# Attention stage of a four-block kernel: row statistics of two norms moved to ScalarE, one outer product to VectorE, fewer TensorE products

## The chip, the cores and the metric

The kernel runs on one core of a Trainium2 chip. Its engines work in parallel, each through its own queue in order: TensorE (products and transposes, shown as PE, its weight loads as PEld), VectorE (DVE), ScalarE (ACT), GpSimd (POOL) and SyncE (SP, which issues transfers). They hand over to one another by semaphores. The metric is device time of one execution in microseconds.

## The reference

The program takes a tensor `x` of 16 sequences of 512 rows and 128 columns and applies four blocks. Each adds to `x` a function of its layer norm:

```python
x = x + mixer(layernorm(x), W1, b1, W2, b2, W3, b3)        # a gated mixer
x = x + ffn(layernorm(x), w1, b1, w2, b2)                  # binarized weights, gelu
x = x + attention(layernorm(x), Wq, Wk, Wv, Wc, Ltri)
x = x + experts(layernorm(x), expert_tokens, W1, b1, ...)  # 8 experts, the best 2 of each row

def layernorm(x):
    m, v = mean(x), var(x)                                 # over the 128 columns
    return (x - m) / sqrt(v + 1e-5)

def attention(X):                                          # 16 heads of 8 columns
    Q, K, V = X @ Wq.T, X @ Wk.T, X @ Wv.T
    KV = einsum('blhd,blhe->blhde', K, V)                  # outer product of each row and head
    Y = einsum('blhd,blhde->blhe', Q, cumsum(KV, axis=1))  # running sum over the sequence
    Lm = Ltri * lower_triangle
    return einsum('hed,blhd->blhe', Lm @ Lm.T, Y) @ Wc.T
```

## The kernel before, in words

Three stages follow one another: mixer and binarized network together, then attention together with the choice of experts, then the experts. The change lies in the second.

Its unit is a sequence of 512 rows, four blocks of 128 (`T` is 4). Every engine runs `attend_route(n, v)` once per period, for n from 0 to 16, as a software pipeline: in period n, with i = n - 1, sequence i has its running sums, sequence i + 1 is normalised and projected to Q, K, V, sequence i - 1 gets its projection added to `x`, and sequence r = i - 2 is normalised for the experts and routed. The order of work in each engine's queue is written out by hand.

Two layer norms are therefore in work at once: stream 0 (the attention's norm, sequence i + 1) and stream 1 (the experts' norm, sequence r). VectorE makes their statistics, `ln_statistics` (four instructions a sequence, line 412), stream 0 at the end of a period, one ahead, and stream 1 at its start; `aggregate` (line 1588) follows. ScalarE's `seeds` (lines 938 to 945) turns the variances of both streams into a first inverse root by Ln and Exp; VectorE's `polish_start`, `polish` and `shifts` (lines 1599 to 1613) do a Newton step; ScalarE's `normalise` (line 951) applies scale and shift. TensorE then transposes (line 1077) and multiplies by the weights (line 1169).

For sequence i the four outer products of K and V (`outer_product`, line 535), 1024 columns a block, are made by GpSimd (blocks 0, 1 and 2, semaphore `k_outer`) and VectorE (block 3, `k_outer_dve`). TensorE's `running_sums` (line 1216) multiplies each with a triangle, in two halves of 512 columns; VectorE's `query` (line 1522) multiplies each half by Q, and `query_sum` (line 1531) adds up. What came before a block is the states' part: `states` (line 1204) sums K'V over the blocks ahead, `mask_states` (line 1514) keeps the heads apart, and `transpose_y` (lines 1184 and 1185) adds it while it transposes Y. `project` (line 1193) and VectorE's `add_projection` (line 1536) end a sequence.

Line 1174 transposes the queries; it is the last work of TensorE in a period, and ScalarE's copy of it (line 925) ends `copy_qkv`. For the experts, `scores` (line 1223) go to VectorE's choice of the best two, `ranks` (line 1231) counts the rows ahead of each, and GpSimd scatters rows to their experts' tables (line 745). In one period VectorE also chooses the expert that the next stage begins with (`choose_leader`, from line 1619).

Some buffers tie the engines together. The running sums use two banks, so each half waits until the query before it in that bank is done (`k_prod`). The seeds' square and the Newton step's first result lie in the same bank as the states.

Of the kernel before, what the change touches and what calls it, by code (L numbers as in the profile page):

```python
# [39 lines left out]
def build(nc, x_in, W1, b1, W2, b2, W3, b3, fw1, fb1, fw2, fb2, Wq, Wk, Wv, Wc, Ltri,  # L40
# [26 lines left out]
    with ExitStack() as ctx:  # L67
# [9 lines left out]
        before = sb("before", [P, P], BF16)  # L77
# [41 lines left out]
        aggr = sb("aggr", [P, 2, T, 2])  # L119
        logv = sb("logv", [P, 2, T])  # L120
        seed = sb("seed", [P, 2, T])
# [192 lines left out]
        ln_aggr = sem("ln_aggr")  # L314
        ln_log = sem("ln_log")
# [226 lines left out]
        def _(sp):  # L542
# [66 lines left out]
            sp.wait_ge(k_outer, 3 * (B - 1))  # L609
# [43 lines left out]
        def _(pool):  # L653
            pool.memset(ident[:, :], 0.0)
            pool.memset(tri[:, :], 1.0)
            pool.memset(ones_bf[:, :], 1.0)
            pool.memset(blockmask[:, :, :], 1.0)
# [4 lines left out]
            for u in range(3):  # L662
# [7 lines left out]
            pool.affine_select(out=before[:, :], in_=ones_bf[:, :], compare_op=ALU.is_gt, fill=0.0, base=0,  # L670
                               pattern=[[1, P]], channel_multiplier=-1)
# [56 lines left out]
            def outer(i, u, t):  # L728
                pool.wait_ge(k_qkv_copied, 5 * i + t + 1)
                if t == 0:  # L730
                    after(pool, k_cum, 8 * i - 6)
                elif t == 1:
                    after(pool, k_cum, 8 * i)
                else:
                    after(pool, k_cum, 8 * i - 2)
                outer_product(pool, u, t).then_inc(k_outer, 1)
# [117 lines left out]
        def _(act):  # L854
# [77 lines left out]
            def seeds(n, i, r):  # L932
# [4 lines left out]
                act.wait_ge(ln_aggr, n)  # L937
                act.activation(logv[:, s, :], aggr[:, s, :, 1], ACT.Ln, bias=eps[:, 0:1]).then_inc(ln_log, 1)
# [6 lines left out]
                act.activation(seedsq[:, s, :], seed[:, s, :], ACT.Square).then_inc(ln_seeded, 1)  # L945

# [14 lines left out]
            def attend_route(n, v):  # L961
# [21 lines left out]
            pipeline(act, 4, 1, attend_route)  # L983
# [88 lines left out]
        def _(pe):  # L1072
# [104 lines left out]
            def transpose_y(i, u):  # L1177
# [19 lines left out]
            def states(i, u):  # L1197
# [4 lines left out]
                for t in range(1, T):  # L1202
                    for s in range(t):
                        last = pe.matmul(sy_ps[:, (t - 1) * D:t * D], qkv[u][:, s, D:2 * D], qkv[u][:, s, 2 * D:3 * D],  # L1204
                                         start=(s == 0), stop=(s == t - 1))
                last.then_inc(k_state, 1)

            def running_sums(i, t):

                if t < 3:  # L1210
                    pe.wait_ge(k_outer, 3 * i + t + 1)
                else:
                    pe.wait_ge(k_outer_dve, i + 1)
# [186 lines left out]
        def _(dve):  # L1400
# [194 lines left out]
            def polish_start(n, i, r):  # L1595
# [3 lines left out]
                dve.scalar_tensor_tensor(resid[:, s, :], aggr[:, s, :, 1], EPS, seedsq[:, s, :], ALU.add, ALU.mult)\  # L1599
                    .then_inc(ln_resid, 1)  # L1600
# [267 lines left out]
```

## Time and profile before

| | us |
|---|---|
| median of 3 runs | 1091.43 |
| lowest and highest | 1087.53 and 1091.9 |
| profiled execution | 1089.14 |
| its span from first to last instruction | 1087.5 |
| TensorE busy (matmul) | 1038.7 |
| VectorE busy | 849.7 |
| GpSimd busy | 568.0 |
| ScalarE busy | 558.1 |

The profiled execution's own time stands 1.6 us over its span. Busy times are sums over three stages with different limits; the attention stage lies about between 183 and 443 us of the span.

### The profile page before, as it was taken

The numbers are of one execution on the slowest core, as the hardware profiler recorded it, in microseconds if no ns is written. First come the engines' busy times: TensorE is split into PE (matmuls) and PEld (weight loads), VectorE is DVE, ScalarE is ACT, GpSimd is POOL, SyncE is SP. The second block draws the span as 40 slices with busy tenths as digits, with TensorE's granted clock in tenths as the row PEclk, the third lists the DMA queues.
The fourth block names the chain that finished last, engine by engine and source line by source line (L and its number), as shares of the span: only waits on it lengthen the run. The fifth ranks groups of instructions, "written<-read, shape, count | busy, mean of one in ns | idle before, by whom it ended". The sixth has DMA issues, their size and how long they took to land.

```text
span 1087.5 us, 25592 instructions
## 1 busy us (share of the span) xinstructions
PE 1038.7 (96%) x7495; PEld 901.4 (83%) x7495; DVE 849.7 (78%) x2758; ACT 558.1 (51%) x1271; POOL 568.0 (52%) x633
## 2 busy tenths in 40 slices
PE   4999999999999999888999999999999999999994
PEld 4577776566666666787999999999999999999994
DVE  7899994999999999965677686776776776776663
ACT  4788885455455454534454454454544544544442
POOL 5333333448888887656544445445445444444343
PEclk9999999999999999998999999999999999999998
DMA  5100000011111113333432333224323323322221
GB/s 155 45 1 0 0 0 1 10 33 40 57 53 38 57 54 95 93 81 69 93 51 50 79 46 88 45 41 93 51 50 73 51 49 74 51 30 31 31 29 15
DMA packets 76434, 54.43 MB, mean 50 GB/s; under 512 B 7924, under 2 KB 70600, under 8 KB 76360
## 3 DMA queue, kind: packets, MB, share of 16 engines
q0 software_dynamic: 26176, 26.89, 14.6%
q1 hardware_dynamic: 50184, 26.66, 9.0%
q8 instruction: 34, 0.56, 0.2%
q14 instruction: 40, 0.33, 0.1%
HBM read 26.90 MB, written 26.62 MB: 49 GB/s over the span
## 4 chain that ended last, share of the span: by engine, by line
PE 80%; DVE 7%; issue 3%; ACT 3%; DMA 3%; POOL 2%; SPq 1%; DVEq 0%; POOLq 0%; ACTq 0%
PE ps L1304 11%; PE ps L1306 11%; PE ps L1305 11%; PE ps L1216 9%; PE ps L1169 4%; PE ps L1120 4%; PE ps L1329 3%; PE ps L1296 3%; PE ps L1331 3%; PE ps L1330 3%; PE ps L1297 3%; PE ps L1298 3%; PE ps L1204 2%; PE ps L1133 2%; PE ps L1077 2%
## 5 line engine op out<-in xcount | busy, mean ns | idle before, releaser
L1304 PE MATMUL ps<-g1h,wh 128*128 128x256 f32 x1072 | 314.5, 293 | 2.7 <-ACT region L1018 2.0
L1306 PE MATMUL ps<-g1h,wl 128*128 128x256 f32 x1072 | 302.4, 282 | 0.0
L1305 PE MATMUL ps<-g1l,wh 128*128 128x256 f32 x1072 | 302.0, 282 | 0.0
L792 POOL DMA_INDIRECT out_dram<-region,ids_cur x134 | 213.1, 1590 | 149.4 <-DVE region L1727 114.2
L1304 PEld LDWEIGHTS ps<-g1h,wh 128*128 128x128 f32 x1072 | 202.4, 189 | 4.2 <-issue 2.5
L1305 PEld LDWEIGHTS ps<-g1l,wh 128*128 128x128 f32 x1072 | 202.9, 189 | 0.0
L1306 PEld LDWEIGHTS ps<-g1h,wl 128*128 128x128 f32 x1072 | 202.3, 189 | 0.0
L745 POOL DMA_INDIRECT dispatched<-xrow,idx x128 | 131.3, 1026 | 50.4 <-issue 32.1
L1023 ACT ACTIVATE region<-ps,ebias 128x256 f32<-128x256 f32 x67 | 31.9, 476 | 239.9 <-PE ps L1331 239.9
L1012 ACT ACTIVATE region<-ps,ebias 128x256 f32<-128x256 f32 x268 | 112.9, 475 | 68.6 <-PE ps L1298 68.4
L1216 PE MATMUL ps<-region,tri 128*128 128x512 f32 x256 | 122.0, 599 | 2.0 <-DVE region L1522 1.5
L1714 DVE TENSOR_TENSOR g2l<-region,g2h 128x256 fp32r<-128x256 f32 x268 | 115.3, 430 | 9.3
L1714 DVE TENSOR_TENSOR g1l<-region,g1h 128x256 fp32r<-128x256 f32 x268 | 114.1, 426 | 9.3
L1018 ACT ACTIVATE region<-ps,ebias 128x256 f32<-128x256 f32 x268 | 105.2, 474 | 15.6 <-PE ps L1306 15.0
L535 POOL TENSOR_TENSOR region<-region 128x1024 f32<-128x1024 f32 x48 | 93.0, 1955 | 36.9 <-ACT region L922 36.1
L1712 DVE CAST g2h<-region 128x256 fp32r<-128x256 f32 x268 | 81.8, 305 | 14.8 <-ACT region L1018 13.4
L1522 DVE TENSOR_TENSOR region<-ps,region 128x512 f32<-128x512 f32 x128 | 85.6, 681 | 7.0 <-PE ps L1216 6.9
L1707 DVE TENSOR_TENSOR xl<-ps,xh 128x256 fp32r<-128x256 f32 x67 | 28.5, 425 | 74.6 <-ACT xh L1005 74.6
L783 POOL COPY ids_cur<-ids_mid 128x2 int32<-128x2 int32 x67 | 13.6, 202 | 130.3 <-DMA out_dram<-region,ids_cur 130.1
L1712 DVE CAST g1h<-region 128x256 fp32r<-128x256 f32 x268 | 77.6, 290 | 4.9 <-PE ps L1306 3.7
L1727 DVE COPY region<-ps 128x256 f32<-128x256 f32 x67 | 28.4, 424 | 67.8 <-PE ps L1337 63.5
L447 POOL TENSOR_TENSOR rstd<-veps,neghalf 128x4 f32<-128x4 f32 x33 | 36.2, 1097 | 80.5 <-DVE veps L438 80.4
(213 smaller groups left out, 2376.7 us busy)
## 6 DMA issues: line engine op xcount, KB each, us to landing
region<-dispatched SPq DMA_DIRECT2D x67, 132.0 KB
wraw<-in_L_ffn_W_dram POOLq DMA_DIRECT2D x24, 256.0 KB
dispatched<-padrow SPq DMA_DIRECT2D x36, 132.0 KB
xres<-in_L_attn_x_dram SPq DMA_DIRECT2D x16, 256.0 KB, 2.9
out_dram<-xres SPq DMA_DIRECT2D x16, 256.0 KB, 2.4
wraw<-in_L_ffn_W_dram POOLq DMA_DIRECT2D x6, 512.0 KB, 4.2
out_dram<-region,ids_cur POOLq DMA_INDIRECT x134, 3.3
dispatched<-xrow,idx POOLq DMA_INDIRECT x128, 2.3
```

The costliest lines, as they stand in the source:

```text
L535: return engine.tensor_tensor(kv[KV_OF[t]].rearrange("p (h e d) -> p h e d", e=HD, d=HD), k4.to_broadcast([P, NH, HD, HD]), v4.to_broadcas ...
L745: pool.indirect_dma_start(out=xdisp, out_offset=bass.IndirectOffsetOnAxis(ap=idx[u][:, k, t:t + 1], axis=0), in_=xrow[u][:, t, :], in_offs ...
L792: pool.indirect_dma_start(out=out, out_offset=bass.IndirectOffsetOnAxis(ap=ids_cur[:, s:s + 1], axis=0), in_=yout[:, s, :], in_offset=None ...
L1012: act.activation(g1f[:, c, :], l1_ps[c % 2][:, :], ACT.Gelu, bias=ebias[p][:, c:c + 1])\
L1018: act.activation(g2f[:, c, :], l2_of(g, c), ACT.Gelu, bias=ebias[p][:, EC + c:EC + c + 1])\
L1216: pe.matmul(cum_ps[half][:, :], tri[:, :], kv[KV_OF[t]][:, half * HALF:half * HALF + HALF], start=True, stop=True).then_inc(k_cum, 1)
L1304: pe.matmul(bank, wh[p][:, at2:at2 + P], g1h[:, k, :], start=(k == 0), stop=False)
L1305: pe.matmul(bank, wh[p][:, at2:at2 + P], g1l[:, k, :], start=False, stop=False)
L1306: last = pe.matmul(bank, wl[p][:, at2:at2 + P], g1h[:, k, :], start=False, stop=(k == EC - 1))
L1522: dve.tensor_tensor(prod[t % 2][:, half * HALF:half * HALF + HALF].rearrange("p (h e d) -> p h e d", e=HD, d=HD), cum_ps[half][:, :].rearr ...
L1712: dve.tensor_copy(gh[:, c, :], gf[:, c, :]).then_inc(hi, 1)
L1714: dve.tensor_tensor(gl[:, c, :], gf[:, c, :], gh[:, c, :].bitcast(F32), ALU.subtract).then_inc(lo, 1)
```

## The change

ScalarE now makes the statistics of both streams. `sum_rows` is an ACTIVATE of a block of 128 columns that also sums its rows, `minus_means` divides by -128, and `sum_squares` squares the rows with the negative mean as bias and sums these. They are put between ScalarE's copies by `statistics(at)`: at -1 ahead of the copies, at 0 to 3 behind the copy of that block of Q, K and V, at 4 behind the copy of the transposed queries. Stream 0's are made for the sequence of the next period, stream 1's likewise, for the sequence whose projection was added in this period. `eventual` is the variance with the small constant added. VectorE loses statistics and aggregation inside the loop (the last two sequences keep them in `tail_norm`), makes the third block's outer product, and adds the projection ahead of the third query.

TensorE transposes Y in its transpose mode and then adds the states' part; the states' six products become three with a repeated operand of 384, 256 and 128 columns; the ranks' fourteen become four with ones and one with a triangle of -1. Left out below: the declarations, the new triangle's setup on GpSimd, the waits of SyncE, the outer-product counts that change with them, and the tail's numbering.

```diff
             def outer(i, u, t):
                 pool.wait_ge(k_qkv_copied, 5 * i + t + 1)
...
                 if live(i):
                     outer(i, u, 1)
-                    outer(i, u, 2)
...
-            def copy_qkv(i, u):
-                after(act, k_outer, 3 * (i - 1))
+            def copy_qkv(i, u, between):
+                after(act, k_outer, 2 * (i - 1))
+                after(act, k_outer_dve, 2 * (i - 1))
                 after(act, k_prod, 2 * T * (i - 1))
...
                         act.activation(qT[u], q_ps[(u + t) % 2][:, :], ACT.Copy).then_inc(k_qkv_copied, 1)
+                    between(t)
...
-                act.wait_ge(ln_aggr, n)
-                act.activation(logv[:, s, :], aggr[:, s, :, 1], ACT.Ln, bias=eps[:, 0:1]).then_inc(ln_log, 1)
+                for v in streams:
+                    act.wait_ge(st_square[v], (i, r + 1)[v])
+                act.activation(logv[:, s, :], squares[:, s, :], ACT.Ln, bias=eps[:, 0:1], scale=1.0 / D).then_inc(ln_log, 1)
+                act.activation(eventual[:, s, :], squares[:, s, :], ACT.Identity, bias=eps[:, 0:1], scale=1.0 / D)
...
+            def sum_rows(v, k, m, t, ready):
+
+                if t == 0:
+                    wait_apart(act, consts, ready)
+                last = act.activation(unused[:, v, t, :], x_of(m)[:, t, :], ACT.Copy, accum_out=rowsum[:, v, t:t + 1])
+                if t == T - 1:
+                    last.then_inc(st_sum[v], 1)
+
+            def minus_means(v, k):
+                act.wait_ge(st_sum[v], k)
+                act.activation(minus_mean[:, v, :], rowsum[:, v, :], ACT.Copy, scale=-1.0 / D).then_inc(st_mean[v], 1)
+
+            def sum_squares(v, k, m, t):
+                if t == 0:
+                    wait_apart(act, consts, (st_mean[v], k))
+                last = act.activation(unused[:, v, t, :], x_of(m)[:, t, :], ACT.Square, bias=minus_mean[:, v, t:t + 1],
+                                      accum_out=squares[:, v, t:t + 1])
+                if t == T - 1:
+                    last.then_inc(st_square[v], 1)
...
+                def statistics(at):
+                    if live(i + 2):
+                        k, m = i + 2, i + 2
+                        if at == -1:
+                            for t in range(T):
+                                sum_rows(0, k, m, t, (f_x, B))
+                        if at == 0:
+                            minus_means(0, k)
+                        if at in (0, 1):
+                            sum_squares(0, k, m, 2 * at)
+                            sum_squares(0, k, m, 2 * at + 1)
+                    if live(i - 1) and not (isinstance(i, int) and i - 1 > B - 3):
+                        k, m = i, i - 1
+                        if at in (2, 3):
+                            sum_rows(1, k, m, 2 * at - 4, (k_x, k))
+                            sum_rows(1, k, m, 2 * at - 3, (k_x, k))
+                        if at == 4:
+                            minus_means(1, k)
+                            for t in range(T):
+                                sum_squares(1, k, m, t)
+
+                statistics(-1)
                 if live(i + 1):
-                    copy_qkv(i + 1, 1 - u)
+                    copy_qkv(i + 1, 1 - u, statistics)
+                else:
+                    for at in range(T + 1):
+                        statistics(at)
...
                     o = yT_ps[:, t * P:t * P + P]
+                    last = pe.matmul(o, yat[u][:, t, :], ident[:, :], start=True, stop=(t == 0), is_transpose=True)
                     if t > 0:
-                        pe.matmul(o, smask[u][:, t - 1, :], qT[u][:, t * P:t * P + P], start=True, stop=False)
-                    last = pe.matmul(o, yat[u][:, t, :], ident[:, :], start=(t == 0), stop=True)
+                        last = pe.matmul(o, smask[u][:, t - 1, :], qT[u][:, t * P:t * P + P], start=False, stop=True)
...
-                for t in range(1, T):
-                    for s in range(t):
-                        last = pe.matmul(sy_ps[:, (t - 1) * D:t * D], qkv[u][:, s, D:2 * D], qkv[u][:, s, 2 * D:3 * D],
-                                         start=(s == 0), stop=(s == t - 1))
+                for s in range(T - 1):
+                    last = pe.matmul(sy_ps[:, s * D:3 * D], qkv[u][:, s, D:2 * D],
+                                     qkv[u][:, s, 2 * D:3 * D].unsqueeze(1).to_broadcast([P, T - 1 - s, D]),
+                                     start=(s == 0), stop=(s == T - 2))
...
-                for t in range(T + 1):
-                    for s in range(min(t + 1, T)):
-                        last = pe.matmul(rank_ps[:, t * NE:t * NE + NE], (before if s == t else ones_bf)[:, :],
-                                         chosen[u][:, s, :], start=(s == 0), stop=(s == min(t, T - 1)))
-                last.then_inc(r_rank, 1)
+                for s in range(T):
+                    pe.matmul(rank_ps[:, s * NE:(T + 1) * NE], ones_bf[:, :],
+                              chosen[u][:, s, :].unsqueeze(1).to_broadcast([P, T + 1 - s, NE]), start=(s == 0), stop=False)
+                pe.matmul(rank_ps[:, 0:T * NE], notyet[:, :], chosen[u][:, :, :], start=False, stop=True)\
+                    .then_inc(r_rank, 1)
...
-                dve.scalar_tensor_tensor(resid[:, s, :], aggr[:, s, :, 1], EPS, seedsq[:, s, :], ALU.add, ALU.mult)\
-                    .then_inc(ln_resid, 1)
+                dve.tensor_tensor(resid[:, s, :], eventual[:, s, :], seedsq[:, s, :], ALU.mult).then_inc(ln_resid, 1)
...
-                if live(r):
-                    ln_statistics(dve, 1, B + r, x_of(r), (k_x, r + 1))
-                if norms:
-                    aggregate(*[(v, B + k) for v, k in ((0, i + 1), (1, r)) if live(k)])
                 if live(i):
                     mask_states(i, u)
...
                 if live(i):
+                    after(dve, k_cum, 8 * i - 2)
+                    outer_product(dve, u, 2).then_inc(k_outer_dve, 1)
                     query_sum(i, u, 0)
...
                     query_sum(i, u, 1)
-                    query(i, u, 2, 0)
-                    query(i, u, 2, 1)
                 if live(i - 1):
                     add_projection(i - 1)
                 if live(i):
+                    query(i, u, 2, 0)
+                    query(i, u, 2, 1)
+                if live(i):
                     query_sum(i, u, 2)
                     query(i, u, 3, 0)
-                if live(i + 2):
-                    ln_statistics(dve, 0, B + i + 2, x_of(i + 2), (f_x, B))
```

## Rows read from the trace of the kernel before

**Rows 1.** View by windows, one period: length; busy us (instructions) of each engine; granted clock; DMA.

```profile
332.25:348.50 16.25, 16.25 (x93) 10.84 (x93) 15.75 (x54) 8.10 (x21) 14.05 (x12) 1.00 0.15 49
```

**Rows 2.** Chain of waits, in time: start, length, work; the queries' transposes, three of them.

```profile
215.06 0.44 PE ps L1174 x4
...
246.80 0.44 PE ps L1174 x4
...
409.40 0.44 PE ps L1174 x4
```

**Rows 3.** Chain of waits through one period.

```profile
335.02 0.44 PE ps L1077 x4
...
338.91 1.72 PE ps L1216 x4
...
342.81 1.54 PE ps L1204 x12
...
344.79 1.72 PE ps L1216 x4
346.50 0.33 PE ps L1231 x14
...
347.16 0.22 PE ps L1184 x2
```

**Rows 4.** Timeline of VectorE, same period: start, length, instructions.

```profile
334.78 1.22 DVE L535 TENSOR_TENSOR region<-region 128x1024 f32<-128x1024 f32 x1
...
337.04 1.28 DVE L1522 TENSOR_TENSOR region<-ps,region 128x512 f32<-128x512 f32 x2
338.24 0.68 DVE L1536 TENSOR_TENSOR xres<-xres,ps 128x512 f32 x1
...
340.56 0.86 DVE L412 BATCH_NORM_STATS2 stats<-xres 128x6 f32 x4
...
344.69 0.62 DVE L1588 BATCH_NORM_AGGREGATE aggr<-stats 128x2 f32<-128x6 f32 x8
...
346.65 0.16 DVE L1599 SCALAR_TENSOR_TENSOR ps<-aggr,ps 128x8 f32<-128x8 f32 x1
...
348.00 1.21 DVE L1531 TENSOR_REDUCE region<-region 128x128 f32<-128x1024 f32 x1
```

**Rows 5.** Timeline of ScalarE, same period; in brackets the idle time before and its releaser.

```profile
334.49 1.64 ACT L951 ACTIVATE xrow<-xres,shift,rstd 128x128 f32 x4
...
344.82 0.60 ACT L925 ACTIVATE region<-ps 128x512 f32<-128x512 f32 x1 [1.49 <-PE ps L1174]
345.34 0.30 ACT L938 ACTIVATE logv<-aggr,eps 128x8 f32<-128x8 f32 x1
...
346.03 0.16 ACT L945 ACTIVATE ps<-seed 128x8 f32<-128x8 f32 x1
```

**Rows 6.** Timeline of ScalarE in the setup: summing instructions over blocks of weights.

```profile
6.38 0.29 ACT L863 ACTIVATE region<-wraw 128x128 f32<-128x128 f32 x1
6.58 0.19 ACT L863 ACTIVATION_READ_ACCUMULATOR region<-wraw 128x1 f32 x1
6.67 0.29 ACT L863 ACTIVATE region<-wraw 128x128 f32<-128x128 f32 x1
```

**Rows 7.** Timeline of VectorE, first instruction of the leader's choice and the row numbers behind it.

```profile
414.18 1.09 DVE L1619 TENSOR_TENSOR seen<-carry,ecap 128x8 f32<-128x8 f32 x1
...
416.73 0.20 DVE L1580 TENSOR_REDUCE idx<-placed 128x8 int32<-128x64 f32 x1
```

**Rows 8.** Timeline of ScalarE at the stage's entry, first copy of Q, K, V.

```profile
183.78 0.49 ACT L922 ACTIVATE region<-ps 128x384 f32<-128x384 f32 x1 [3.41 <-DVE xres L1490]
```

**Rows 9.** Waits of TensorE, 430 to 450 us: total, times, longest.

```profile
PE ps L1185 <- DVE region L1531: 1.8, 1, 1.8
```

**Rows 10.** Chain of waits, one product behind that wait.

```profile
443.18 0.43 PE ps L1185 x2
```

**Rows 11.** View by windows, the stretch around it.

```profile
442.20:445.70 3.50, 3.47 (x28) 3.32 (x28) 3.19 (x20) 2.54 (x7) 2.03 (x5) 0.53 0.12 41
```

More of the change, by code:

```diff
@@ L76, in build @@
         tri = sb("tri", [P, P])
-        before = sb("before", [P, P], BF16)
+        notyet = sb("notyet", [P, P], BF16)
         ones_bf = sb("ones_bf", [P, P], BF16)
@@ L119, in build @@
         aggr = sb("aggr", [P, 2, T, 2])
+        rowsum = sb("rowsum", [P, 2, T])
+        minus_mean = sb("minus_mean", [P, 2, T])
+        squares = sb("squares", [P, 2, T])
+        eventual = sb("eventual", [P, 2, T])
         logv = sb("logv", [P, 2, T])
+        unused = sb("unused", [P, 2, T, D])
         seed = sb("seed", [P, 2, T])
@@ L314, in build @@
         ln_aggr = sem("ln_aggr")
+        st_sum = sem2("st_sum")
+        st_mean = sem2("st_mean")
+        st_square = sem2("st_square")
         ln_log = sem("ln_log")
@@ L608, in _ @@
             sp.wait_ge(k_yT, B - 1)
-            sp.wait_ge(k_outer, 3 * (B - 1))
+            sp.wait_ge(k_outer, 2 * (B - 1))
+            sp.wait_ge(k_outer_dve, 2 * (B - 1))
             for u in range(2):
@@ L656, in _ @@
             pool.memset(ones_bf[:, :], 1.0)
+            pool.memset(notyet[:, :], -1.0)
             pool.memset(blockmask[:, :, :], 1.0)
@@ L669, in _ @@
                                pattern=[[1, P]], channel_multiplier=-1)
-            pool.affine_select(out=before[:, :], in_=ones_bf[:, :], compare_op=ALU.is_gt, fill=0.0, base=0,
-                               pattern=[[1, P]], channel_multiplier=-1)
+            pool.affine_select(out=notyet[:, :], in_=notyet[:, :], compare_op=ALU.is_ge, fill=0.0, base=0,
+                               pattern=[[-1, P]], channel_multiplier=1)
             pool.affine_select(out=blockmask[:, :, :], in_=blockmask[:, :, :], compare_op=ALU.is_ge, fill=0.0,
@@ L731, in outer @@
                     after(pool, k_cum, 8 * i - 6)
-                elif t == 1:
+                else:
                     after(pool, k_cum, 8 * i)
-                else:
-                    after(pool, k_cum, 8 * i - 2)
                 outer_product(pool, u, t).then_inc(k_outer, 1)
@@ L977, in attend_route @@
                     copy_xT(1, B + r)
+                def statistics(at):
[19 more added lines that the diff above has]
+                statistics(-1)
                 if live(i + 1):
-                    copy_qkv(i + 1, 1 - u)
+                    copy_qkv(i + 1, 1 - u, statistics)
+                else:
+                    for at in range(T + 1):
+                        statistics(at)
             act.preload_act_table_set("natural_log_exp_and_others")
             act.wait_ge(f_x, B)
-            pipeline(act, 4, 1, attend_route)
+            pipeline(act, 4, 1, attend_route, early=2)
             def split_weights(e, p, parts):
@@ L1201, in states @@
                 after(pe, ln_shift, i)
[L1202 to L1205 removed]
+                for s in range(T - 1):
+                    last = pe.matmul(sy_ps[:, s * D:3 * D], qkv[u][:, s, D:2 * D],
+                                     qkv[u][:, s, 2 * D:3 * D].unsqueeze(1).to_broadcast([P, T - 1 - s, D]),
+                                     start=(s == 0), stop=(s == T - 2))
                 last.then_inc(k_state, 1)
             def running_sums(i, t):
[L1210 to L1211 removed]
+                if t < 2:
+                    pe.wait_ge(k_outer, 2 * i + t + 1)
                 else:
[L1213 removed]
+                    pe.wait_ge(k_outer_dve, 2 * i + t - 1)
                 for half in range(2):
@@ L1612, in shifts @@
                 dve.wait_ge(ln_polished, n)
-                dve.scalar_tensor_tensor(shift[:, s, :], rstd_ps[:, s, :], -1.0, aggr[:, s, :, 0], ALU.mult, ALU.mult)\
-                    .then_inc(ln_shift, 1)
+                dve.tensor_tensor(shift[:, s, :], rstd_ps[:, s, :], minus_mean[:, s, :], ALU.mult).then_inc(ln_shift, 1)
             def choose_leader():
@@ L1776, in tail_norm @@
             def tail_norm(n):
-                ln_statistics(dve, 1, 2 * B - 2 + n, x_of(B - 2 + n), (k_x, B - 1 + n))
-                aggregate((1, 2 * B - 2 + n))
-                dve.wait_ge(ln_aggr, B + 1 + n)
+                ln_statistics(dve, 1, B + n, x_of(B - 2 + n), (k_x, B - 1 + n))
+                aggregate((1, B + n))
+                dve.wait_ge(ln_aggr, 1 + n)
                 dve.tensor_scalar(veps[:, 1, :], aggr[:, 1, :, 1], EPS, None, ALU.add).then_inc(t_veps, 1)
```

## The prediction, made before the changed kernel was run

> **What bounds the kernel now.** The change touches one stage, the attention over sixteen sequences, so I read that stage alone. The view by windows comes first: in one period of the loop, 16.25 us long, TensorE is busy 16.25, VectorE 15.75, GpSimd 14.05 and ScalarE 8.10, with TensorE granted its full clock, 1.00, the 2.4 GHz level [rows 1]. The chain of waits then gives the period. The transposes of qT are the last work of each TensorE period; they lie ten periods apart at 246.80 and 409.40, so one lasts 16.26 us [rows 2]. Inside a period every piece of the chain is TensorE [rows 3]: TensorE is the bound, and VectorE is 0.5 us behind it.
>
> I count time from the first running sum of a period (344.79 in the period shown, 328.53 in the one before). Two distances matter later. The fourth running sum starts at 338.91, which is +10.38, and from it to the next period's start TensorE has a fixed run of products: 5.88 us.
>
> VectorE's row shows where the two engines meet [rows 4]. It starts `polish_start` at 346.65 (+1.86), and that instruction found ScalarE's seeds ready: in ScalarE's row the four small instructions of the seeds run from 345.34 to 346.19 (+0.55 to +1.40), straight behind the copy of qT at 344.82 [rows 5]. They could run so early because VectorE had made the statistics itself before +0.44.
>
> **The change part by part.** *TensorE.* Four identity products become transposes: a plain product costs 0.22 us (two passes), four transposes of this size 0.44, so 0.44 goes. The ranks' 14 products take 0.33; five are left, with longer rows: 0.1 to 0.2 goes. The states keep their columns (six blocks of 128 become rows of 384, 256 and 128) in half the passes. Their twelve passes take 1.54 where four transposes of the same columns suggest 12 x 0.11 = 1.32; the 0.22 over it is, I take it, the first weight load, which waits for a copy and will do so still. So 0 to 0.22 goes, and I take 0.13 [rows 3]. In all TensorE alone could run a period in 15.4 to 15.7.
>
> *VectorE.* Two groups of four statistics (0.86 each, 1.7) and the aggregation (0.62) go; the outer product of the third block comes, 1.22, as the fourth block's is now [rows 4]. Its work falls by about 1 us, to 14.7.
>
> *GpSimd* loses one outer product of three. Its scatters wait for the row numbers of the same period, which come at +4.3 now (the sum at 348.00 and its 1.13) and will come some 2.6 us later; it has more idle time than that in the new period (17.75 against 14.05 of work, less a product), so I cost this at nothing.
>
> *ScalarE* gets sixteen sums per period. The weight setup at the start shows such a pair: an ACTIVATE with a sum, its accumulator read 0.20 later, the next pair 0.29 after the first [rows 6]. So eight row sums cost 8 x 0.29 = 2.3. The squares also take a per-partition bias, which no summing row here has. From below a pair costs 0.29 as well. From above: the normalisation, with two per-partition operands, takes 1.64 for four, 0.41 each [rows 5], and the read adds 0.09: 0.50. One operand lies between: I take 0.39, 3.1 for eight. With the means and the extra `eventual` (0.2 each), ScalarE comes to some 14.1 us: no bound by itself.
>
> But where do they stand? The second norm's squares are issued in `copy_qkv` after the copy of qT, and the next instruction in ScalarE's queue is the seeds. VectorE waits for these at `polish_start`, and behind that wait stands all the rest of its period: the second half of the first query, the new outer product, every later query. So, from the period's start:
>
> - the copy of qT, as before, to +0.55; the mean, one dependent small step (three of the seeds take 0.69, so 0.23 each), +0.78;
> - four squares, 4 x 0.39, +2.34; the last read ends 0.10 later, +2.44;
> - the seeds, 0.85, with `eventual` in between 0.1: done at +3.4.
>
> VectorE has nothing but the first half query ahead of it (half of the first running sum, 0.86, and 0.6 for the query, about +1.5). It stands still for 1.9 us: more than the 1 us of work it was relieved of. Then, by its rows: from `polish_start` to the first query sum 1.35 now, of which I take 1.25 as places will not wait for ranks; the new outer product and the sum, 1.13 each (334.78 to 337.04 holds both); row numbers 0.14 of a 0.2 instruction [rows 7]; two half queries 1.20; the fourth block's product 1.13; the sum 1.13; the projection's addition, now ahead of the third query, 0.60 of its 0.68; and the half query that the fourth running sum waits for, 0.68. That is 8.39, so +11.8. TensorE's first weight load behind a late operand is the 0.22 above: the fourth running sum starts at +12.0, 1.6 later than now. Behind it stand the same 5.88 us less 0.13 of the states. **The new period is 12.0 + 5.75 = 17.75 us, 1.5 longer**, and it closes on itself: the end of qT starts ScalarE's squares. TensorE's savings in ranks and transposes fall before the second and third running sums, where it now waits for VectorE's queries, and are worth nothing.
>
> The sum. The fifth to fourteenth periods: 10 x 1.5 = 15.0. The third and fourth, where the first late seeds stand, took 31.74 together (215.06 to 246.80) and will take about 35.3: +3.5. The fifteenth also chooses the leader, 2.55 us of VectorE (414.18 to 416.73) [rows 7], part hidden in TensorE's lead now, all of it on the binding queue then: +1.5 + 1.3. The last: +1.5. The first two have no late seeds, but the outer product, 1.13, now precedes the second query: +1.0 together (0 to 2.3). The entry: ScalarE makes the next sequence's four sums, 1.2, ahead of its first copy (183.78) [rows 8], and its squares between the next copies: +1.6 (1.2 to 2.2). Together +25.4 on the profiled execution's 1089.14: **1114.5 us**. That execution lies 0.2% under the median of the runs shown, 1091.43, and inside their spread (1087.53 to 1091.9); I predict 1115.
>
> **The rivals.** *TensorE stays the bound: faster.* By the shares it is the fullest engine and its work shrinks. If the seeds were ready when VectorE gets there, the period would be 15.5, 0.75 shorter: 14 x 0.75 = 10.5 less, the entry's 1.6 more: 1080 us. For it speaks VectorE's lighter queue; against it the place of the squares. It decides from the seeds' end: at +1.9 or earlier the period is no longer than now, and I have +3.4, where even pairs of 0.29 leave +3.0. The Trainium skill (Perfetto Trace Analysis, Identifying the Most-Contended Engine and Optimizing Scalar/DVE Operations) says to work first on the engine with the highest occupancy, and that a saturated VectorE may hand work to ScalarE; by that rule alone this rival's 1080 would be the answer. The trace speaks against it as shown: the handed-over work stands in a chain, not in ScalarE's idle time.
>
> *The clock falls as well: slower still.* TensorE will stand still for about 1 us several times a period. Late in this stage it waited 1.8 us for VectorE [rows 9 to 11], and the window from there on has a granted clock of 0.53, mostly the 1.2 GHz level; products of 0.22 us took 0.43 there, seven of them 1.5 us more. If each of 13 periods lost that in its last run of products, 20 us would be added: 1135. Against it: each single wait I expect is shorter than that one. The Trainium skill (TensorE: Matmul & The Clock Gate, A second HAM failure mode: psum-queue depth-cycling) tells of a kernel whose frequent short idles between groups of products made the clock swing between its levels; by it this rival's 1135 would come.
>
> *The wait is hidden in part.* If VectorE's half queries find their running sums so early that it makes up the 1.9 us elsewhere, the period stays near 16.3 and the time within 0.5%. Its rows leave no idle time in which to do so.
>
> **How the numbers follow.** Chances: the late seeds as worked out 0.82; TensorE's bound 0.09; the clock 0.05; hidden in part 0.04. The likeliest gives 1115. Its bounds: squares of 0.29 or 0.50, -0.4 or +0.44 a period, -6 or +6; the states -1 or +2; entry and first periods -1.5 or +2; hand-overs between engines, some 0.15 a period either way, 2. Not all fall together: 1101 to 1127, which leaves out the two other cases and the clock's, under 2 in 10. Within 0.5% is about what a measurement of this kernel can tell from no change. Faster 0.09, same 0.04, slower 0.87.
>
> **What would show it.** In the new profile: the transposes of qT 17.75 us apart; VectorE idle nearly 2 us before `polish_start`, released by ScalarE's last seed instruction; squares behind the copy of qT with about 0.39 from pair to pair; TensorE waiting for VectorE before the second, third and fourth running sums; ScalarE near 14 us busy a period. I am wrong if the period is set by TensorE's own work, if the accumulating pairs overlap much more than in the setup, or if the granted clock falls inside the loop.

## The result, and the profile after

| | before | after |
|---|---|---|
| median, us (4 runs of each, run together) | 1090.68 | 1122.08 |
| profiled execution, us | 1089.14 | 1121.77 |
| steady period of the stage, us | 16.26 | 17.98 |

The ratio is 1.0272, 95% interval 1.0249 to 1.0295: slower by 31 us, where +24 was forecast. The starts of qT's transposes, taken from TensorE's timeline in both traces, divide the 32.6 us by which the two profiled executions differ:

| stretch | forecast, us | measured, us |
|---|---|---|
| entry, up to the first transposes of qT | +1.6 | +2.5 |
| first two periods | +1.0 | +1.6 |
| third and fourth | +3.5 | +3.9 |
| fifth to fourteenth (10 x 17.98 against 10 x 16.26) | +15.0 | +17.25 |
| fifteenth, with the leader | +2.8 | +2.3 |
| last | +1.5 | +1.6 |
| expert stage | 0 | +3.4 |

A period of the new kernel in the view by windows (length, busy us and instructions of TensorE, its weight loads, VectorE, ScalarE and GpSimd, granted clock, DMA), for [rows 1]:

```profile
326.61:344.62 18.01, 16.11 (x76) 9.70 (x75) 14.97 (x38) 13.76 (x57) 11.79 (x10) 1.00 0.15 45
```

No engine fills the period any more. The granted clock stays 1.00, the 2.4 GHz level. TensorE's timeline in this period, for [rows 2, 3]:

```profile
326.61 0.60 PE L1231 MATMUL ps<-ident,region 128*128 128x128 f32 x4
327.04 1.88 PE L1273 MATMUL ps<-region,tri 128*128 128x512 f32 x4
...
331.14 1.98 PE L1273 MATMUL ps<-region,tri 128*128 128x512 f32 x4 [0.95 <-POOL region L543]
...
335.06 1.98 PE L1273 MATMUL ps<-region,tri 128*128 128x512 f32 x4 [0.61 <-DVE region L1579]
...
339.11 1.98 PE L1273 MATMUL ps<-region,tri 128*128 128x512 f32 x4 [0.34 <-DVE region L1579]
...
343.21 1.56 PE L1260 MATMUL ps<-region 128*128 128x384 f32 x6
344.62 0.60 PE L1231 MATMUL ps<-ident,region 128*128 128x128 f32 x4
345.05 1.45 PE L1273 MATMUL ps<-region,tri 128*128 128x512 f32 x3
```

TensorE now stands still ahead of the second running sum (for GpSimd's product), the third and the fourth (for VectorE's queries). The fourth starts 12.07 after the first, 339.11 against 327.04. ScalarE's timeline in the next period, for [rows 5, 6]:

```profile
345.25 0.60 ACT L933 ACTIVATE region<-ps 128x512 f32<-128x512 f32 x1 [0.56 <-PE ps L1231]
345.75 0.20 ACT L968 ACTIVATE minus_mean<-rowsum 128x4 f32<-128x4 f32 x1
346.03 0.40 ACT L973 ACTIVATE unused<-xres,minus_mean 128x128 f32 x1
...
346.43 0.39 ACT L973 ACTIVATE unused<-xres,minus_mean 128x128 f32 x1
...
347.20 0.39 ACT L973 ACTIVATE unused<-xres,minus_mean 128x128 f32 x1
...
347.71 0.30 ACT L948 ACTIVATE logv<-squares,eps 128x8 f32<-128x8 f32 x1
...
348.45 0.16 ACT L956 ACTIVATE ps<-seed 128x8 f32<-128x8 f32 x1
```

Between the copy of qT and the logarithm, which followed at once before, now stand the mean and four squares, 0.39 from pair to pair. The last seed starts 3.40 after the first running sum (345.05 in TensorE's timeline). Before, it was 1.41: 346.03 in [rows 5] less 344.62, where TensorE's timeline of that kernel has this sum; the row stands further below. VectorE, for [rows 4]:

```profile
346.11 0.69 DVE L1579 TENSOR_TENSOR region<-ps,region 128x512 f32<-128x512 f32 x1 [0.26 <-PE ps L1273]
348.64 0.17 DVE L1656 TENSOR_TENSOR ps<-eventual,ps 128x8 f32<-128x8 f32 x1 [1.84 <-ACT ps L956]
...
349.88 1.22 DVE L543 TENSOR_TENSOR region<-region 128x1024 f32<-128x1024 f32 x1
351.01 1.21 DVE L1588 TENSOR_REDUCE region<-region 128x128 f32<-128x1024 f32 x1
...
353.46 1.22 DVE L543 TENSOR_TENSOR region<-region 128x1024 f32<-128x1024 f32 x1
...
356.32 1.28 DVE L1579 TENSOR_TENSOR region<-ps,region 128x512 f32<-128x512 f32 x2
```

It waits 1.84 us at `polish_start`, released by the last seed, and then has not a gap up to the half query that the fourth running sum waits for. The waits from 250 to 400 us, some eight periods (total, times, longest):

```profile
POOL dispatched L753 <- DVE idx L1637: 32.8, 8, 4.2
...
DVE ps L1656 <- ACT ps L956: 14.9, 8, 1.9
...
PE ps L1273 <- POOL region L543: 7.8, 8, 1.2
```

### The profile page after: what moved, and what is told of

It is laid out like the page before. It is cut to its first block, busy times and chain, and to the rows that moved or that the text cites. A ratio compares the mean times of both kernels' runs of the same rounds, so it can differ in the third digit from the quotient of the medians.

```text
span 1120.1 us, 25161 instructions
## 1 busy us (share of the span) xinstructions
PE 1036.8 (93%) x7191; PEld 883.7 (79%) x7191; DVE 838.2 (75%) x2542; ACT 640.4 (57%) x1780; POOL 535.9 (48%) x618
## 4 chain that ended last, share of the span: by engine, by line
PE 52%; DVE 3%; DMA 2%; issue 1%; POOL 1%; ACT 1%; POOLq 0%; SPq 0%; ACTq 0%; DVEq 0%
PE ps L1361 11%; PE ps L1363 11%; PE ps L1362 11%; PE ps L1353 3%; PE ps L1355 3%; PE ps L1386 3%; PE ps L1354 3%; PE ps L1388 3%; PE ps L1387 3%; PE ps L1342 1%; PE ps L1394 1%; DMA out_dram<-region,ids_cur 1%; DMA region<-dispatched 1%; POOL dispatched L753 1%; POOL out_dram L799 0%
## 5 line engine op out<-in xcount | busy, mean ns | idle before, releaser
L753 POOL DMA_INDIRECT dispatched<-xrow,idx x128 | 127.8, 999 | 100.9 <-DVE idx L1637 65.4
L1273 PE MATMUL ps<-region,tri 128*128 128x512 f32 x256 | 125.3, 610 | 30.8 <-DVE region L1579 19.3
L1273 PEld LDWEIGHTS ps<-region,tri 128*128 128x128 f32 x256 | 43.1, 189 | 78.2 <-DVE region L1579 39.6
L543 POOL TENSOR_TENSOR region<-region 128x1024 f32<-128x1024 f32 x32 | 62.6, 1958 | 48.6 <-ACT region L930 46.8
L1353 PE MATMUL ps<-xh,wh 128*128 128x256 f32 x268 | 77.6, 290 | 0.8 <-DVE xl L1759 0.7
```

The lines of the kernel that those rows point to most:

```text
L753: pool.indirect_dma_start(out=xdisp, out_offset=bass.IndirectOffsetOnAxis(ap=idx[u][:, k, t:t + 1], axis=0), in_=xrow[u][:, t, :], in_offs ...
L1273: pe.matmul(cum_ps[half][:, :], tri[:, :], kv[KV_OF[t]][:, half * HALF:half * HALF + HALF], start=True, stop=True).then_inc(k_cum, 1)
L1353: pe.matmul(bank, wh[p][:, cols], xh[:, :], start=True, stop=False)
```

## The experiments

All timed in three to five rounds beside the kernel before. "Steady period" is the mean of the sixth to fourteenth periods; the fifth is a longer one in several kernels (16.84 in tensor_part, 16.67 in early_gpsimd). The theory is that of the prediction: late seeds hold VectorE's queue, and the new product in that queue adds its own length. The rivals: ScalarE simply has too much to do; or TensorE or GpSimd sets the period.

| kernel | built on | steady period, us | median, us | ratio to before, interval |
|---|---|---|---|---|
| squares_early | after | 16.98 | 1107.27 | 1.0138 [1.0110, 1.0166] |
| outer_on_gpsimd | after | 16.84 | 1103.17 | 1.0108 [1.0086, 1.0130] |
| four_more_late | after | 19.51 | 1138.96 | 1.0443 [1.0420, 1.0466] |
| four_more_idle | after | 17.98 | 1120.44 | 1.0262 [1.0239, 1.0286] |
| tensor_part | before | 16.26 | 1088.92 | 0.9992 [0.9981, 1.0002] |
| outer_alone | before | 16.97 | 1100.26 | 1.0100 [1.0081, 1.0120] |
| early_both | squares_early | 15.6 / 17.15 by turns | 1095.66 | 1.0058 [1.0044, 1.0073] |
| entry_on_vector | early_both | 15.6 / 17.15 by turns | 1092.82 | 1.0030 [1.0018, 1.0041] |
| early_gpsimd | squares_early | 16.26 | 1094.31 | 1.0025 [1.0014, 1.0036] |
| reorder | entry_on_vector | 15.84 | 1088.61 | 0.9977 [0.9968, 0.9987] |
| reorder_late | reorder | 16.49 | 1097.81 | 1.0054 [1.0040, 1.0068] |
| products_apart | reorder | 16.47 | 1092.04 | 1.0010 [0.9998, 1.0022] |

**squares_early: the second norm's sums and squares ahead of the copy of qT.**

```diff
-                        if at in (2, 3):
-                            sum_rows(1, k, m, 2 * at - 4, (k_x, k))
...
-                        if at == 4:
-                            minus_means(1, k)
+                        if at == 1:
+                            for t in range(T):
+                                sum_rows(1, k, m, t, (k_x, k))
+                        if at == 2:
+                            minus_means(1, k)
+                        if at in (2, 3):
+                            sum_squares(1, k, m, 2 * at - 4)
+                            sum_squares(1, k, m, 2 * at - 3)
```

> The changed kernel with ScalarE's statistics at other places, same instructions: stream 0's row sums between the two copies of transposed rows, stream 1's row sums behind the second copy of Q, K, V, its mean and squares behind the third and fourth, so that nothing stands between the copy of qT and the seeds. Late seeds (the theory): VectorE's wait of 1.8 us before polish_start goes, the period falls from 17.98 to 16.2 to 16.5 us, the time by 14 x 1.6 to about 1099 us. Rival, ScalarE has too much work: it has as much as before, so 1119 to 1125. Rival, the outer product that VectorE took over is the cause by itself: it is still there, 1119 to 1125.

Missed, 1107 us: the wait for the seeds is gone and 1.0 us of the 1.72 with it, but not the rest. The new product and GpSimd's beside it, in the timeline of all engines:

```profile
339.91 1.96 POOL L543 TENSOR_TENSOR region<-region 128x1024 f32<-128x1024 f32 x1
341.35 1.62 DVE L543 TENSOR_TENSOR region<-region 128x1024 f32<-128x1024 f32 x1
342.01 1.98 PE L1274 MATMUL ps<-region,tri 128*128 128x512 f32 x4 [0.67 <-POOL region L543]
...
344.15 1.27 DVE L1580 TENSOR_TENSOR region<-ps,region 128x512 f32<-128x512 f32 x2
```

VectorE's product overlaps GpSimd's for 0.52 us and takes 1.62 instead of 1.22. The second running sum waits 0.67 for GpSimd, but VectorE, with its queue full up to there, reads that sum only at 344.15, without a wait.

**outer_on_gpsimd: the change, with the third block's product where it was.**

```diff
                     outer(i, u, 1)
+                    outer(i, u, 2)
...
-                    after(dve, k_cum, 8 * i - 2)
-                    outer_product(dve, u, 2).then_inc(k_outer_dve, 1)
```

> The changed kernel with the third block's outer product back on GpSimd and its counts as before. Late seeds: the queue behind polish_start is shorter by that product's 1.13 us, VectorE's wait stays near 1.8 us, period about 16.9; with two shorter first periods 16 x 1.1 = 17 us less: about 1105. Rival, the outer product is the cause by itself: back to 1087 to 1093. Rival, ScalarE's work: 1119 to 1125.

The period falls by 1.14, the length of the product in VectorE's queue (1.13), and the wait at `polish_start` stays. Waits, 250 to 400 us:

```profile
DVE ps L1659 <- ACT ps L959: 16.8, 9, 1.9
```

So the two additions stand one behind the other in the same chain, as forecast.

**four_more_late and four_more_idle: four more squares per period, their sums unused, behind the copy of qT or in ScalarE's idle time.**

```diff
+            def extra_squares(m):
+                for t in range(T):
+                    act.activation(scraps[:, t, :], x_of(m)[:, t, :], ACT.Square, bias=minus_mean[:, 0, t:t + 1],
+                                   accum_out=surplus[:, t:t + 1])
```

> The changed kernel with four more squares, whose sums nobody reads, in 13 periods, put behind the copy of qT ahead of the others. Late seeds: the chain from qT to the seeds grows by 4 x 0.39 = 1.56 us, so the period does, 13 x 1.56 = 20 us more: about 1142. Rival, ScalarE's work: also about 1142. Rival, the outer product: the squares are beside the point, 1119 to 1125.

> The same four more squares in the same 13 periods, but between ScalarE's two copies of transposed rows, where it waited 1.8 us for TensorE. Late seeds: they fit into that wait, so 1119 to 1126. Rival, ScalarE's work: the same 20 us more as at the other place, about 1142.

Late, they cost 1.53 us a period, 4 x 0.38; idle, nothing. The waits of the first and the view by windows of the second, 250 to 400 us:

```profile
DVE ps L1665 <- ACT ps L958: 27.1, 8, 3.4
```

```profile
250.00:400.00 150.00, 135.19 (x612) 81.48 (x611) 124.77 (x324) 127.06 (x534) 99.72 (x86) 1.00 0.14 45
```

VectorE's wait grows from 1.84 to 3.4, while 127 us of ScalarE's work in place of 114.7 changes no period. Place, not load, is the cost: that rival falls.

**tensor_part: the kernel before, with TensorE's transposes, states and ranks of the change.**

```diff
+                    last = pe.matmul(o, yat[u][:, t, :], ident[:, :], start=True, stop=(t == 0), is_transpose=True)
...
-                    last = pe.matmul(o, yat[u][:, t, :], ident[:, :], start=(t == 0), stop=True)
```

> The kernel before with TensorE's part of the change alone: transposes, three products for the states, five for the ranks. The account so far: TensorE's work falls by some 0.6 us a period, but VectorE (15.75 of 16.26 us) and GpSimd, whose products and scatters follow one another without a wait, stand right behind it, so the period goes to about 16.0 and the time down by 3 us, to 1088 (1085 to 1090). Rival, TensorE bounds the stage by a margin and its work is the key: period 15.6, 9 us less, 1082.

The period did not get shorter, against the forecast of 16.0: 16.26 to the hundredth, though TensorE has less to do. GpSimd's timeline of this kernel, one period from 329.73 to 345.99:

```profile
329.73 3.87 POOL L535 TENSOR_TENSOR region<-region 128x1024 f32<-128x1024 f32 x2
333.76 1.00 POOL L746 DMA_INDIRECT dispatched<-xrow,idx  x1 [0.17 <-issue]
335.07 1.44 POOL L746 DMA_INDIRECT dispatched<-xrow,idx  x1 [0.30 <-issue]
...
341.56 1.96 POOL L535 TENSOR_TENSOR region<-region 128x1024 f32<-128x1024 f32 x1
...
345.99 3.86 POOL L535 TENSOR_TENSOR region<-region 128x1024 f32<-128x1024 f32 x2
```

Three products and eight scatters follow one another. Ahead of a scatter stand gaps of 0.17 or 0.30 to 0.31, in every period from 250 to 400 us, and none is longer; the profile puts 60 of these 73 down to issue, which is time without a wait that it shows. GpSimd's busy time is 14.05 of 16.25 in [rows 1], yet its queue is full: the gaps are the rest.

**outer_alone: the kernel before, with only the third block's product moved to VectorE.**

```diff
-                    outer(i, u, 2)
...
+                    after(dve, k_cum, 8 * i - 2)
+                    outer_product(dve, u, 2).then_inc(k_outer_dve, 1)
                     query_sum(i, u, 0)
```

> The kernel before with nothing but the third block's outer product moved from GpSimd to VectorE, at the place that the changed kernel gives it. VectorE has its statistics still, so 15.75 + 1.13 = 16.9 us a period at least: 14 x 0.65 = 9 us more, about 1100 (1097 to 1104). Rival, GpSimd holds the period and is set free: 16.0 or less, 1084 to 1089.

As expected, 16.97: VectorE's 15.75 and the product's 1.22. The view by windows (third figure, VectorE):

```profile
250.00:400.00 150.00, 147.07 (x812) 94.78 (x810) 149.69 (x477) 72.78 (x187) 103.81 (x89) 1.00 0.14 46
```

**early_both: early squares, and the third block's product ahead of the masking of the states.** **entry_on_vector: the same, the first norm of the stage made by VectorE.**

```diff
+                    dve.wait_ge(k_qkv_copied, 5 * i + 3)
+                    after(dve, k_cum, 8 * i - 2)
+                    outer_product(dve, u, 2).then_inc(k_outer_dve, 1)
                     mask_states(i, u)
```

> The run with early squares, and VectorE's outer product of the third block moved ahead of mask_states, where VectorE waits for TensorE. Late seeds and the queue behind them: both terms of the loss are gone; from the first half query to the fourth running sum 7.5 us in place of 8.95, so a period of 15.6 to 15.9 us, and with the later entry 1085 to 1089. Rival, ScalarE's work or its many small instructions cost something wherever they stand: 1095 or more.

> The same, and the first sequence's statistics at the stage's entry by VectorE, as before the change, so that ScalarE's first copies are not behind eight sums. The entry's 1.5 to 2.5 us come back: 1083 to 1087. If the entry cost nothing, the same time as the run before.

Both missed, as long and short periods now alternate. The timeline of all engines in a long period of early_both:

```profile
311.88 1.96 POOL L543 TENSOR_TENSOR region<-region 128x1024 f32<-128x1024 f32 x1
314.01 1.80 POOL L753 DMA_INDIRECT dispatched<-xrow,idx  x1 [0.17 <-issue]
...
317.11 1.96 POOL L543 TENSOR_TENSOR region<-region 128x1024 f32<-128x1024 f32 x1
...
319.19 1.98 PE L1274 MATMUL ps<-region,tri 128*128 128x512 f32 x4 [1.48 <-POOL region L543]
...
320.35 0.69 DVE L1580 TENSOR_TENSOR region<-ps,region 128x512 f32<-128x512 f32 x1 [1.29 <-PE ps L1274]
```

The second product stands behind two scatters; TensorE waits for it, 1.48 us here, and VectorE 1.29 for TensorE. The kernel reorder, below, takes these scatters away, and the alternation goes. Moving the entry's norm back brought the first transposes of qT from 189.4 to 187.2 and 2.8 us in all.

**early_gpsimd: early squares, the third block's product on GpSimd.** The edits of squares_early and outer_on_gpsimd together.

> The change with the squares early, and the third block's product back on GpSimd. Theory that GpSimd's queue holds the period of the kernel before as firmly as TensorE's (three products and eight scatters with their gaps make 16.26 us): the period is 16.26 again although VectorE has one product and eight statistics less and TensorE has its shorter products, and the time is 1090 to 1093 (the entry's 2 us stay). Rival (only TensorE and VectorE bound): 15.6 to 15.8, 1081 to 1085.

The period is 16.26 again. VectorE has 129.06 us of work in these 150 where it had 145.11, and TensorE its shorter products; GpSimd's queue alone is as before. The time is 1.3 us above the range. The first transposes of qT come 3.4 us later than before: 2.1 is the entry, as expected, and 1.3 came about ahead of the stage, whose first row sum starts at 185.12 (183.78 in [rows 8]). Views by windows of it, and of the kernel before, 250 to 400 us:

```profile
250.00:400.00 150.00, 145.16 (x677) 90.15 (x676) 129.06 (x345) 125.71 (x512) 129.82 (x102) 1.00 0.16 49
```

```profile
250.00:400.00 150.00, 150.00 (x850) 100.29 (x849) 145.11 (x486) 75.55 (x197) 129.96 (x102) 1.00 0.15 48
```

**reorder: GpSimd's two products back to back, three scatters behind them.** On top of entry_on_vector.

```diff
                     outer(i, u, 1)
+                if live(i - 4):
+                    scatter(i - 4, u, range(5, SCATTERS))
                 if live(i - 3):
-                    scatter(i - 3, 1 - u, range(BEFORE_OUTER))
+                    scatter(i - 3, 1 - u, range(5))
                 if live(i + 1):
                     outer(i + 1, 1 - u, 0)
-                if live(i - 3):
-                    scatter(i - 3, 1 - u, range(BEFORE_OUTER, SCATTERS))
```

> Early squares, the third block's product early on VectorE and the entry's first norm on VectorE, as in the kernel entry_on_vector, with one edit on GpSimd: three of a sequence's eight scatters (it was two) are issued behind the next period's second product instead of ahead of it, so that both products stand back to back. Theory (the alternation of 15.6 and 17.15 us is GpSimd's chain row numbers, six scatters, product, two scatters, product, on which TensorE waits up to 1.8 us): the wait goes, the period becomes even, 15.6 to 15.9 us, and the time 1079 to 1085. Rival (contention): GpSimd's two products now cover the whole of VectorE's product, which then takes 2.1 us or more instead of 1.22, and since VectorE stands still for some 0.1 us only in a short period, the period is 16.0 to 16.4 and the time 1086 to 1093.

Both were right in part: the alternation is gone, and VectorE's product takes 2.2 to 2.3 us. The view by windows from 250 to 400 us, then the products in the timeline of all engines:

```profile
250.00:400.00 150.00, 147.93 (x698) 92.17 (x699) 149.27 (x360) 127.58 (x523) 117.52 (x96) 1.00 0.17 51
```

```profile
323.61 3.86 POOL L544 TENSOR_TENSOR region<-region 128x1024 f32<-128x1024 f32 x2
...
326.25 2.32 DVE L544 TENSOR_TENSOR region<-region 128x1024 f32<-128x1024 f32 x1
```

VectorE is full. It is the one kernel whose interval lies below the kernel before, by 0.2%; that is within the 0.5% named in the prediction. In the profiled executions the expert stage begins 3.5 us earlier than in the kernel before (its first product at 443.47 against 446.92) and then takes 2.9 longer.

**reorder_late: VectorE's product 6 us later, beside scatters.**

```diff
-                    outer_product(dve, u, 2).then_inc(k_outer_dve, 1)
                     mask_states(i, u)
...
                     row_numbers(q, 1 - u)
+                if live(i):
+                    outer_product(dve, u, 2).then_inc(k_outer_dve, 1)
```

> As reorder, and VectorE's product of the third block stands behind the row numbers, some 6 us later, where GpSimd issues scatters. Theory of the chain and theory of contention together: no product of VectorE overlaps one of GpSimd's, all take 1.20 to 1.22 us, the period is 15.5 to 15.8 and the time 1078 to 1084, below the kernel before. Rival: the scatters that run beside it, or the running sum that waits for this block, take the gain back; then the period is 16.0 or more, and TensorE's largest wait is for VectorE's product.

The theory missed: the product is short, and the period longer all the same. Waits, 250 to 400 us:

```profile
PEld ps L1276 <- DVE region L1582: 17.0, 36, 1.0
...
DVE region L1574 <- PE ps L1263: 7.5, 10, 0.8
```

VectorE now waits for the states with nothing to do, 0.8 us a period, and TensorE later waits for the queries that the product has pushed back. In its early place the product filled that wait.

**products_apart: GpSimd's products set apart by one scatter, VectorE's one step earlier.**

```diff
                     outer(i + 1, 1 - u, 0)
+                if live(i - 3):
+                    scatter(i - 3, 1 - u, range(5, 6))
...
+                    outer_product(dve, 1 - u, 2).then_inc(k_outer_dve, 1)
                 if live(r):
                     best_experts(r)
```

> As reorder, with GpSimd's two products set apart by one scatter and VectorE's product of the third block moved a little up, ahead of its search for the best experts, so that it runs beside that scatter. Theory (in reorder VectorE works 149.27 us of 150, and 1.0 to 1.1 us of every period is its product stretched from 1.22 to 2.2 or 2.3 us by GpSimd's): the product overlaps GpSimd's for 0.4 us at most and takes 1.2 to 1.5 us, the scatter beside it up to 1.8; the period falls from 15.85 to 15.2 to 15.5 us and the time from 1088.6 to 1079 to 1084. Rival (the product was no cost in itself, the period is set by the chain over VectorE, ScalarE's copies and GpSimd): the product is short, VectorE stands still for 0.5 us or more of a period instead, and the period stays at 15.8 to 16.0, the time at 1087 to 1090.

Missed: every second period the product meets GpSimd's whole. The timeline of all engines, such a period and the next:

```profile
327.76 3.30 DVE L544 TENSOR_TENSOR region<-region 128x1024 f32<-128x1024 f32 x1
...
328.00 1.96 POOL L544 TENSOR_TENSOR region<-region 128x1024 f32<-128x1024 f32 x1
...
344.58 1.22 DVE L544 TENSOR_TENSOR region<-region 128x1024 f32<-128x1024 f32 x1
...
344.64 2.03 POOL L754 DMA_INDIRECT dispatched<-xrow,idx  x1 [0.17 <-issue]
```

The forecast overlap of 0.4 us at most was the error. The periods, 16.3 and 16.6 by turns, differ far less than the two lengths of the product, 3.30 and 1.22, so something else holds them too; it was not followed up.

## Why the prediction came out as it did

- **The chain of late seeds: right, and shown.** The seeds end 2.0 us later than before, as forecast: by the timelines 3.56 after the first running sum (348.61 less 345.05) against 1.57 (346.19 less 344.62). The prediction's +3.4 and +1.40 count from the start in the chain of waits, 344.79, which lies 0.17 later. VectorE waits 1.84 (1.9 forecast) and makes none of it up, the squares are 0.39 apart, and the fourth running sum starts at +12.0 to 12.1 (12.0). four_more_late and four_more_idle move the chain and the load apart; only the chain counts.
- **The run of TensorE behind the fourth running sum: mis-sized.** 5.94 (345.05 less 339.11), not 5.75. The same work in the timeline of the kernel before:

```profile
338.75 1.88 PE L1216 MATMUL ps<-region,tri 128*128 128x512 f32 x4
...
342.74 1.61 PE L1204 MATMUL ps<-region 128*128 128x128 f32 x12
344.19 0.60 PE L1174 MATMUL ps<-ident,region 128*128 128x128 f32 x4
344.62 1.88 PE L1216 MATMUL ps<-region,tri 128*128 128x512 f32 x4
```

  From start to start the states took 1.45 there and take 1.41 now: they gave 0.04, not 0.13. And a running sum that has waited takes 1.82 to the next work on TensorE (339.11 to the scores at 340.93) where it took 1.72 in [rows 3], a cost I had not counted. With some 0.05 ahead of it, this makes 17.98 of 17.75, 2.3 us over ten periods.
- **Entry: 2.1, inside the forecast of 1.2 to 2.2.** The table has 2.5, but 0.46 of it lies ahead of the stage. ScalarE's timeline at the entry of the changed kernel:

```profile
184.24 0.31 ACT L962 ACTIVATE unused<-xres 128x128 f32<-128x128 f32 x1 [3.50 <-DVE xres L1547]
...
185.42 0.47 ACT L930 ACTIVATE region<-ps 128x384 f32<-128x384 f32 x1
```

  ScalarE gets its first work of the stage at 184.24, where [rows 8] have 183.78. In the seven kernels that begin the stage with these sums this moment lies anywhere from 182.01 to 185.12, so it tells nothing of the change. The four row sums take 1.18 (1.2 forecast), and squares between the later copies the rest. entry_on_vector gives 2.2 back. The first two periods came out 0.6 over.
- **The expert stage: not foreseen**, +3.4, 2.8 of it in the first quarter of that stage. The stretch from the last transposes of qT to the end differs by 7 us among these kernels without order, so what of it belongs to the change stays open. Without it and the 0.46 ahead of the stage, 28.7 of the 32.6 us are left, for the 25.4 of the forecast.
- **"TensorE is the bound, and VectorE is 0.5 us behind it": failed by omission.** GpSimd holds the period of the kernel before: tensor_part and early_gpsimd keep 16.26 whatever TensorE and VectorE are spared. Its busy time, 14.05, hid it; its queue shows only gaps of issue and no wait, and is full.
- **Hence the price and the deciding point of the first rival were wrong.** "At +1.9 or earlier the period is no longer than now": squares_early met that and had 16.98. Early squares alone give 1.0 of the 1.72 us back (squares_early), the product out of VectorE's queue alone 1.14 (outer_on_gpsimd), and both together 1.72 and no more (early_gpsimd), as GpSimd's queue then holds the period at 16.26. By the Trainium skill's rule to optimize the engine of highest occupancy first (Perfetto Trace Analysis, Identifying the Most-Contended Engine), read on TensorE's busy share as the prediction did, the time would have been 1080. In that section the Trainium skill judges VectorE, ScalarE and GpSimd by this share, and TensorE by others. 1122 was measured, and sparing TensorE alone was worth nothing here.
- **GpSimd's later scatters "at nothing": true of this kernel, and by luck.** The second running sum waits 0.95 for GpSimd's product, where the prediction named VectorE. VectorE comes to that sum without a gap, so the wait costs nothing while VectorE's chain is this long. In early_both, where the chain is shorter, it reaches VectorE: 1.48 us of TensorE, 1.29 of VectorE.
- **The clock fell nowhere in the loop**: 1.00 granted, although TensorE stands still three times a period, for 0.95, 0.61 and 0.34 us in the one shown. The clock's rival falls.

## What to carry to other kernels

Work moved to an idle engine costs by its place in the chain: four squares behind the copy that the next step waits for cost 1.5 us a period, the same four in ScalarE's idle time nothing. Before calling one engine the bound, look through each engine's queue for one period: an engine that is 86% busy can be full if all its gaps are issue. When a bound is lifted, the next one can stand close by; here three engines were within 0.5 us of one another, and a change that relieves one and loads another must be counted on all.

## What the runs showed of the hardware

VectorE's product of two 1024-column operands in SBUF hardly advances while GpSimd makes the same kind of product; GpSimd's keeps 1.94 to 1.97 us in all fourteen kernels.

| overlap with GpSimd's product, us | VectorE's product, us |
|---|---|
| none | 1.20 to 1.22, once 1.27 |
| 0.4 | 1.46 to 1.54 |
| 0.5 | 1.54 to 1.63 |
| 0.7 | 1.81 to 1.84 |
| 0.9 to 1.0 | 1.98 to 2.12 |
| 1.2 | 2.25 to 2.33 |
| 1.9 to 2.0 | 2.98 to 3.31 |

The Trainium skill (SBUF — State Buffer, Who interferes with whom) says that a VectorE instruction with two inputs in SBUF contends with a GpSimd instruction that reads SBUF. The Trainium skill also says (SBUF — State Buffer, SBUF: two separate sides) that whichever of the two starts first holds the shared ports for the whole instruction. The blocking agrees with these rows; the order does not: in products_apart VectorE started first, 327.76 against 328.00, and still ended 1.10 us behind GpSimd. So it went in all five periods of that kernel in which VectorE led, by 0.25 to 0.26 us, as far as the profile's starts on GpSimd, which are rough, can be trusted. A scatter suffers in turn: in before, reorder, reorder_late and products_apart nearly every scatter that began during VectorE's product ended 0.83 to 0.88 us behind that product, whether it began early (2.03 us long, in the rows of products_apart) or late (1.12); alone it takes 0.96.
